# Scaled attention scores written back to PSUM before the bias is added, in a four-layer kernel on eight cores

## What was changed

The product of scores and inverse norms is written over the scores in their PSUM bank, and no longer to `sc` in SBUF. The bias addition of L1 then reads PSUM and writes `sc`, as that of the other layers does, and it is this addition that now signals `scores_used` and that waits until `sc` is free.

```diff
                 def scaled():
+
                     ve.wait_ge(scores_done, tile + 1)
-                    if tile >= 2:
-                        ve.wait_ge(pr_ready, 2 * (tile - 2) + half + 1)
                     norms_of = qr[:, :, t, :].rearrange("p g (n s) -> p g n s", s=2)[:, :, :, half]
-                    tt(sc_of(tile)[:, heads, 0:S].rearrange("p (g n) j -> p g n j", g=2),
-                       scores_ps[:, heads, :].rearrange("p (g n) j -> p g n j", g=2),
-                       norms_of.unsqueeze(3).to_broadcast([P, 2, HALF // 2, S]), ALU.mult).then_inc(scores_used, 1)
+                    products = scores_ps[:, heads, :].rearrange("p (g n) j -> p g n j", g=2)
+                    own.add(tt(products, products, norms_of.unsqueeze(3).to_broadcast([P, 2, HALF // 2, S]), ALU.mult))
@@
                 def biased():
                     if tile % (NG * TPG) == 0 and half == 0:
                         ve.wait_ge(bias_ready, ATTENTIONS.index(name) + 1)
-                    if cosine:
-                        ve.wait_ge(scores_used, 2 * tile + half + 1)
-                        own.add(tt(sc_of(tile)[:, heads, 0:S], sc_of(tile)[:, heads, 0:S], bias[:, heads, :], ALU.add))
-                        return
-                    ve.wait_ge(scores_done, tile + 1)
+                    if not cosine:
+                        ve.wait_ge(scores_done, tile + 1)
                     if tile >= 2:
                         ve.wait_ge(pr_ready, 2 * (tile - 2) + half + 1)
                     tt(sc_of(tile)[:, heads, 0:S], scores_ps[:, heads, :], bias[:, heads, :], ALU.add).then_inc(scores_used, 1)
 
                 def top():
-                    if not cosine:
-                        ve.wait_ge(scores_used, 2 * tile + half + 1)
+                    ve.wait_ge(scores_used, 2 * tile + half + 1)
                     nc.vector.tensor_reduce(mx[:, heads], sc_of(tile)[:, heads, :], AX_X, ALU.max).then_inc(max_ready, 1)
```

## What the kernel has to compute

```python
q = (xn @ Wq).reshape(b, n, 16, 64)          # one key and value head for all 16
q, k = l2norm(q) * q_scale, l2norm(k) * k_scale
sim  = einsum('bhid,bjd->bhij', q, k) * 8.0  # SCALE
sim  = sim + bias                            # by relative position, and causal
attn = softmax(sim)
out  = layernorm(einsum('bhij,bjd->bhid', attn, v) @ Wout)
x    = x + out
```

## Where the time went without the edit

| | |
|---|---|
| time, median of 3 runs | 445.19 us (445.14 to 445.63) |
| time of the profiled execution | 445.42 us |
| its span, slowest core | 443.7 us |
| busy: PE / VectorE / ScalarE / GpSimd | 88% / 66% / 47% / 38% |
| chain that ended last: PE / VectorE | 55% / 22% |
| of it the scaling (L1741) / the addition in L1 (L1753) | 2% / 3% |

### Profiler output for the unedited kernel

The page is one execution under the profiler, slowest core; times in us unless marked ns, Lnnn a source line. Parts: engine busy times, 40 slices in busy tenths (PEclk is TensorE's granted clock), DMA queues, the critical chain, the costliest instruction groups (busy, mean ns, idle before and its releaser), DMA issues.

```text
span 443.7 us, 9311 instructions; the slowest of 8 cores (439.8 to 443.7 us)
## 1 busy us (share of the span) xinstructions
PE 389.4 (88%) x3682; PEld 299.3 (67%) x3682; DVE 290.7 (66%) x644; ACT 210.2 (47%) x382; POOL 167.6 (38%) x242
## 2 busy tenths in 40 slices
PE   4797997898899777899785989999999988999984
PEld 4675765665567554667564768888888876767663
DVE  2636778699715999427997675974655514668862
ACT  1465474455454454664644323423335456564641
POOL 5465254457300564202673170400000203556751
PEclk9698999899999999998998899999999999999999
DMA  7853000320000008400000005600000000000020
GB/s 191 144 108 112 9 2 3 63 94 1 1 0 3 1 3 233 124 1 3 1 1 0 1 0 136 128 1 1 1 1 1 0 1 0 3 2 2 1 73 24
DMA packets 24788, 16.40 MB, mean 37 GB/s; under 512 B 10896, under 2 KB 23976, under 8 KB 24744
## 3 DMA queue, kind: packets, MB, share of 16 engines
q1 hardware_dynamic: 24744, 15.80, 14.5%
HBM read 14.74 MB, written 1.06 MB: 36 GB/s over the span
## 4 chain that ended last, share of the span: by engine, by line
PE 55%; DVE 22%; issue 10%; ACT 5%; POOL 4%; DMA 1%; SPq 1%; ACTq 0%; DVEq 0%; POOLq 0%
PE y_ps L782 9%; PE proj_ps L696 7%; PE pair_ps L696 7%; PE scores_ps L900 6%; DVE den L1773 3%; PE y_ps L930 3%; PE prT_ps L900 3%; PE pv_ps L930 3%; DVE sc L1753 3%; PE pv_ps L900 3%; PE prT_ps L746 3%; DVE sc L1741 2%; PE pv_ps L763 2%; DVE sc L1758 2%; DVE y_sb L1628 2%
## 5 line engine op out<-in xcount | busy, mean ns | idle before, releaser
L1387 POOL TENSOR_TENSOR sc<-sc,mx 128x520 f32<-128x520 f32 x48 | 50.7, 1056 | 115.4 <-DVE mx L1763 115.3
L782 PE MATMUL y_ps<-wo_late,oT 128*128 128x256 f32 x240 | 62.6, 399 | 7.2 <-ACT oT L1110 6.9
L1128 ACT ACTIVATE prT<-prT_ps 128x512 f32<-128x512 f32 x48 | 28.4, 592 | 62.8 <-PE prT_ps L746 62.8
L782 PEld LDWEIGHTS y_ps<-wo_late,oT 128*128 128x128 f32 x240 | 44.6, 199 | 13.7 <-ACT oT L1110 7.0
L1396 POOL TENSOR_TENSOR pr<-sc,rc 128x512 f32<-128x512 f32 x48 | 52.4, 1091 | 0.0
L1123 ACT ACTIVATE sc<-sc 128x520 f32<-128x520 f32 x48 | 30.4, 633 | 22.2 <-POOL sc L1387 22.0
L1773 DVE TENSOR_REDUCE den<-sc 128x8 f32<-128x520 f32 x48 | 32.7, 681 | 11.9 <-ACT sc L1123 11.8
L782 PE MATMUL y_ps<-wo_early,oT 128*128 128x256 f32 x128 | 33.6, 397 | 5.3 <-DVE wo_late L1556 2.2
L1763 DVE TENSOR_REDUCE mx<-sc 128x8 f32<-128x520 f32 x48 | 33.4, 695 | 4.2 <-DVE sc L1758 0.5
L746 PE MATMUL prT_ps<-ident,pr 128*128 128x128 f32 x192 | 30.8, 284 | 5.7 <-POOL pr L1396 4.6
L1404 POOL TENSOR_TENSOR rstd<-rs_in,minus_half 128x4 f32<-128x4 f32 (+2 forms) x12 | 10.2, 851 | 60.9 <-DVE rs_in L1507 60.8
(11 more groups left out here) (356 smaller groups left out, 924.4 us busy)
## 6 DMA issues: line engine op xcount, KB each, us to landing
wq_landing<-in_L_cond_Wq SPq DMA_DIRECT2D x3, 1024.0 KB, 7.0
X<-in_x SPq DMA_DIRECT2D x4, 256.0 KB, 5.0
wo_early<-in_L_cond_Wo SPq DMA_DIRECT2D x1, 1024.0 KB, 9.4
wo_late<-in_L_cond_Wout SPq DMA_DIRECT2D x1, 1024.0 KB, 8.6
wo_early<-in_L_cond_w_down SPq DMA_DIRECT2D x1, 1024.0 KB, 7.7
wq_landing<-in_L_cond_w_gate SPq DMA_DIRECT2D x2, 512.0 KB, 9.6
qT<-in_L_cond_w_up SPq DMA_DIRECT2D x2, 512.0 KB, 8.5
wo_late<-in_L_cond_Wo SPq DMA_DIRECT2D x1, 1024.0 KB, 8.7
```

What stands on the lines that cost most here:

```text
L782: last = nc.tensor.matmul(y_bank(tile), oT[:, tile % 2, n, :], w["wo"][:, n, :], start=(n == 0), stop=(n == NP - 1))
L1128: nc.scalar.activation(prT[:, part, :], prT_ps[:, :, :], ACT.Copy).then_inc(prT_ready, 1)
L1387: nc.gpsimd.tensor_tensor(sc_of(tile)[:, heads, :], sc_of(tile)[:, heads, :], mx[:, heads].unsqueeze(2).to_broadcast([P, HALF, S + 1]), AL ...
```

## Measured

New time over old: 0.9946, so faster.

The kernel after the change takes 442.88 us (median of 4 runs, 442.19 to 443.39), the one before 445.16 us on the same chip (4 runs, 444.92 to 445.63). The ratio is 0.9946, with a 95% interval from 0.9929 to 0.9964: 2.3 us faster, between 1.6 and 3.2. The profiled execution took 443.39 us, its slowest core 441.7 us from first to last instruction. Now and then an execution of one of the kernels of this document is some per cent longer, with a lower granted clock on the cores of one die; all ratios and their intervals leave such executions out, the medians of the experiments do not (2 of 10, 1 of 4, 2 of 11 and 1 of 2 executions, in their order, and 1 of the 19 of the kernel before).

A forecast was written before the change was run, and what follows sets the result against it. VectorE was taken to set the pace in the second layer's eight tiles. 2.9 us saved on 16 additions, nearly all reaching the end, against up to 0.8 us for the scalings' PSUM writes, gave 442.5 us, range 441.5 to 444.3 us.

The forecast's parts named there:

- The size of the saving: Second layer's bias addition: 870 ns with both operands in SBUF, 686 from PSUM; 0.18 us for each of 16 halves, 2.9 us.
- The price: The duration forecast for the second layer's addition from PSUM, taken from the last layer's same addition: 680 to 692 ns.
- That it reaches the end: Second layer's eight tiles: VectorE sets the pace, PE has over a microsecond spare per tile; nearly all 2.9 us come off.
- The write to PSUM: Second layer's scaling: writing PSUM taken as the same as PSUM to SBUF, 680 ns; up to 0.05 us more apiece, 0.8 in all.
- the way to a loss: Scaling written to PSUM takes 0.9 us: 3.5 us added against 2.9 saved, about 445.8 us; chance of slower 0.07.
- The later release of the banks: Second layer: PE gets its banks back after the addition, about 0.8 us later; 1.1 us are left, so it costs nothing.

## Afterwards

### Why the prediction was right, with one cost missed and one not needed

The prediction was that the second layer's bias addition gets 0.18 us shorter in each of 16 half tiles once its first operand comes from PSUM, that nearly all of these 2.9 us come off the end, and that at most 0.8 us go to the scaling's write to PSUM: 442.5 us. Measured: 442.88 us, from 445.16 us before.

**Main cause.** The addition with both operands in SBUF waits for GpSimd, and the same addition with one operand in PSUM does not. With the scaling still going to SBUF, but the addition's input moved to PSUM and the release of the banks with it, the kernel took 442.89 us against 445.72 us for the kernel before on the same chip, ratio 0.9937 (0.9913 to 0.9962), and its additions fell from a mean of 870 ns to 691 ns; with the release moved alone it took 447.38 us. When both operands were left in SBUF and GpSimd was held back until the addition was over, the addition fell from 0.98 us to 0.69 us. The Trainium skill says the same (SBUF — State Buffer, Who interferes with whom): a VectorE instruction with two SBUF inputs contends with a GpSimd instruction that reads SBUF, and one with at most one SBUF input, outside VectorE's 2-port modes, does not. The traces agree, 0.98 us against 0.69 us beside the same subtraction of GpSimd.

**The size of the saving** was right: 16 x (0.870 - 0.691) = 2.9 us. In the trace before, the additions took 0.98 us in the second half of a tile and 0.74 us in the first, by how much of GpSimd's work they ran into; 0.69 us in the three first halves where GpSimd was idle; and 1.26 us in the very last half. The price was taken from the last layer's additions, which were said to run beside GpSimd's work. The row cited for it did not show that, but the trace does: 11 of those 16 overlap a GpSimd instruction, and none takes over 692 ns.

**That it reaches the end** was right, since the chain of waits lies on VectorE through nearly all of these eight tiles, and TensorE, busy for 6.8 to 6.9 us of a tile's 8.3, kept up. They shrank from 70.13 us to 67.67 us, and the whole kernel by 2.3 us.

**The write to PSUM** was allowed up to 0.8 us for all 16 scalings; it costs 8 ns a piece, 0.13 us in all. With the scaling's output alone moved to PSUM the kernel took 445.44 us against 445.72 us, ratio 0.9986, and the eight tiles were unchanged at 70.1 us. So the way to a loss, a scaling of 0.9 us, was not there.

**The later release of the banks**, from the addition and no longer from the scaling, costs nothing in the change, as forecast: the addition ends 1.5 us before TensorE begins the next scores. It is not free everywhere, though. Moved alone, with the addition still in place in SBUF, the kernel took 447.38 us against 445.72 us, ratio 1.0029 (1.0008 to 1.0049). Nobody waited for the banks, which were free at least 1.1 us before TensorE's next scores; the additions began 0.07 us earlier, ran longer beside GpSimd and grew to a mean of 922 ns.

**What the sum missed** is one stop of VectorE. After the change it stands still for 0.46 us once, between an addition and its maximum in the first tile of the second group; it is there on all eight cores (this is the slowest one):

```profile
206.03 0.69 DVE L1757 TENSOR_REDUCE mx<-sc 128x8 f32<-128x520 f32 x1 [0.46 <-DVE sc L1753]
```

Here the addition starts 1.15 us before its maximum, elsewhere 0.80 us, so 0.35 us are lost. With it the account closes: 2.88 - 0.13 - 0.35 = 2.40 us, against 2.46 us in the tiles. The kernels with the late release alone and with the release and the addition's input have such a stop at another tile (0.48 and 0.47 us). So it stands in this layer in the three kernels whose addition releases the banks, and in none of the three whose scaling does. It is not new as such: all six, the kernel before among them, have one of 0.50 to 0.53 us in the first half tile of the first layer. What causes it, and whether the moved release brings it into this layer, was not tried and stays open.

### What to carry to other kernels

When a VectorE instruction shows several durations for one shape, as 692 to 1261 ns here, look at what GpSimd does beside it before looking at its size; if one of two inputs can be read from PSUM, the spread goes, here for 8 ns more in the instruction that has to write there. Compare it with a sister of the same shape that has that form: the last layer's additions at 686 ns gave the price of 691 ns nearly in full. And a change that only starts such an instruction earlier can make it longer.

### What the runs showed that was not expected

**How long the addition waits.** In these traces it is stretched by the time for which it overlaps GpSimd's instruction, less about 0.14 us. The overlap is GpSimd's start plus its duration, less the addition's start; the stretch is the duration less 0.69 us. In the last tile before the change, for one:

```profile
231.55 1.06 POOL L1387 TENSOR_TENSOR sc<-sc,mx 128x520 f32<-128x520 f32 x1
231.90 1.26 DVE L1753 TENSOR_TENSOR sc<-sc,bias_late 128x512 f32<-128x512 f32 x1
```

| kernel | overlap, us | stretch, us |
|---|---|---|
| before, first half | 0.20 | 0.05 |
| release moved alone, first half | 0.26 | 0.12 |
| before, second half | 0.43 | 0.29 |
| release moved alone, second half | 0.50 | 0.36 |
| before, last tile | 0.71 | 0.57 |
| GpSimd held, last tile of the slowest core | 1.12 | 0.97 |

Each microsecond of overlap beyond the first 0.14 us costs a whole one. That fits a wait until GpSimd is nearly through and then the full work; of two engines at half speed each one would cost half. The Trainium skill calls it "an exclusive lock" (SBUF — State Buffer, Who interferes with whom) under which the second to issue "fully blocks" until the first finishes (same page, Summary: rules for kernel authors), and these six pairs agree with it but for the 0.14 us. It works the other way too. In the last tile before the change, a GpSimd subtraction that began 0.16 us into an addition of 0.75 us took 1.72 us, and 1.27 us once the addition read PSUM; 0.59 us of overlap, less 0.14, is the 0.45 us of difference:

```profile
229.88 1.72 POOL L1443 TENSOR_TENSOR up_low<-qT,up_high 128x512 fp32r<-128x512 f32 x1
```

```profile
227.22 1.27 POOL L1443 TENSOR_TENSOR up_low<-qT,up_high 128x512 fp32r<-128x512 f32 x1
```

**The step between two VectorE instructions.** In the second layer an instruction of 0.68 or 0.69 us that signals `scores_used` is followed by its dependent after 0.78 to 0.80 us (0.82 or 0.83 us in the layer's very first half), one that signals VectorE's own counter after 0.71 to 0.73 us, whether it writes SBUF or PSUM. I had put the difference down to the memories, and forecast 443.7 and 444.1 us for the two halves of the change where 442.89 and 445.44 us came out. In all these kernels each half tile has one step of either kind; the change only swaps them, which is why the durations alone gave the right sum. Before a dependent of `scores_used` the program has two waits in a row, on VectorE's own counter and then on `scores_used`. That there are two is not what takes the 0.07 us: after the change the addition too has two waits before it, on the own counter and then on `pr_ready`, and starts 0.72 us after its scaling, as where the first of these stands alone (0.71 or 0.72 us). What takes it was not tried and stays open.
